# A recommender tower on eight cores: NOT results copied into field rows, remainder terms and biases by DMA, y stored as one row

## The edit

NOT results no longer get masked and added. A slot number is worked out for each field row (its own slot, or slot 0 or 1 where the field is negated), ScalarE loads the six numbers into registers and copies each half row from the slot that its register names. The clears of the rows are gone. The remainder starts from a broadcast load of one bias; two accumulating DMAs add the other, eight accumulating gathers add the fields, and VectorE adds the two NOT terms. The other biases come by one broadcast load in place of a split, four matmuls and four copies at the start; warm-up matmuls go from 10 to 18. The bias block is no longer loaded ahead of the first unit. At the end y is written to column 0 of a cleared block, turned by TensorE, copied to one partition and stored as one row.

```diff
-BIAS_ROW = {"n2": 0, "z": 2}
-BIASES = 4
-LATE_BIAS = {"o1": 0}
-LATE_W3 = 2 * COLS
-LATE_COLS = LATE_W3 + T2
-LATE_AT = AT["n2", 1] + 6
-WARM_UPS, WARM_MORE = 10, 2
-BIAS_IN = 6
-BLO = 64
-BSTACK = BLO + BIAS_IN
-PICK = BIASES * P
+BIAS_AT = {"n2": 0, "o1": H}
+W3_AT = 2 * H
+BIAS_COLS = W3_AT + T2
+BIAS_LOAD_AT, REM_LOAD_AT = 10, 14
+WARM_UPS, WARM_MORE = 18, 2
...
-POOL_FIELDS = [n for n in FIELD_FILLS if FILLS[n].slot in X_HID or (FILLS[n].slot, FILLS[n].k0) == (SECOND[1], 0)]
-DVE_FIELDS = [n for n in FIELD_FILLS if n not in POOL_FIELDS]
...
-BLEND_AT = [AT["n2", 1] - 1] * 2 + [AT["n2", 1]] + [AT["a1", 0] - 1] * 2 + [AT["a1", 0] + 1, AT["a1", 0] + 2]
+PLACE_AT = [AT["n2", 1] - 1] * 4 + [AT["a1", 0] - 1] * 4 + [AT["a1", 0] + d for d in (1, 2, 3, 4)]
+SOURCES_AT = AT["n1", 1]
+REM_AT = (AT["a1", 1] + 2, AT["a1", 1] + 4)
...
-        bias = sb("bias", [P, BIASES, COLS])
-        late = sb("late", [P, LATE_COLS])
+        bias = sb("bias", [P, BIAS_COLS])
...
-                    sp.dma_start(late[:, :], late_bias.to_broadcast([P, LATE_COLS])).then_inc(late_in, 16)
+                if u == BIAS_LOAD_AT:
+                    sp.dma_start(bias[:, :], vectors.to_broadcast([P, BIAS_COLS])).then_inc(bias_in, 16)
+                if u == REM_LOAD_AT:
+                    sp.dma_start(rem[:, :], or_bias.to_broadcast([P, H])).then_inc(rem_set, 16)
                 sp.wait_ge(w_split, u - RAW + 1)
                 load(u)
-            sp.wait_ge(y_ready, 1)
-            sp.dma_start(y_dram, y_sb[:, :]).then_inc(y_out, 16)
+            sp.wait_ge(y_stored, 1)
+            sp.dma_start(y_dram.rearrange("p o -> o p"), y_row[:, :]).then_inc(y_out, 16)
...
-            def clear(dst):
-                pool.memset(dst, 0.0).then_inc(cleared, 1)
-            clear(rem[:, :])
             for c in range(2):
                 gather_not(c)
                 pool.memset(mark[:, c:c + 1], 0.0).then_inc(sent, 1)
-            for s in range(NOTS, SLOTS):
-                clear(rows[:, s, :])
             pool.wait_ge(lists_ready, 3)
             for s in range(NOTS, SLOTS):
-                pool.wait_ge(cleared, s)
                 gather(rows[:, s, :], tables, L_PAIR + s - NOTS, row_in[s])
+            pool.wait_ge(rem_set, 16)
+            for i in range(ANDS):
+                if i:
+                    pool.wait_ge(rem_in, 16 * i)
+                pool.dma_start(rem[:, :], and_bias.to_broadcast([P, H]), accum_op=ALU.add).then_inc(rem_in, 16)
             pool.wait_ge(lists_ready, 4)
-            pool.wait_ge(w_hi, UNPAIRED_FROM + 1)
-            def add_unpaired(f):
-                if f:
-                    pool.wait_ge(rem_in, 16 * f)
+            for f in range(F):
+                pool.wait_ge(rem_in, 16 * (ANDS + f))
                 gather(rem[:, :], tables, L_REST + f, rem_in, ALU.add)
-            add_unpaired(0)
-            steps = 0
-            for m, n in enumerate(POOL_FIELDS):
-                f = FILLS[n]
-                cols = slice(f.k0 * P, f.k0 * P + COLS)
-                pool.wait_ge(row_in[f.slot], 16)
-                pool.wait_ge(not_ready, NOTS * (f.k0 // FB + 1))
-                for k in range(NOTS):
-                    if steps >= 2:
-                        pool.wait_ge(pool_blended, steps - 1)
-                    part = scaled[:, (steps % 2) * COLS:(steps % 2 + 1) * COLS]
-                    pool.tensor_tensor(part, negated[:, k, cols], is_not[:, k, f.slot:f.slot + 1].to_broadcast([P, COLS]),
-                                       ALU.mult).then_inc(pool_scaled, 1)
-                    steps += 1
-                    pool.wait_ge(pool_scaled, steps)
-                    if steps > 1:
-                        pool.wait_ge(pool_blended, steps - 1)
-                    pool.tensor_tensor(rows[:, f.slot, cols], rows[:, f.slot, cols], part, ALU.add).then_inc(pool_blended, 1)
-                add_unpaired(1 + m)
-            for f in range(1 + len(POOL_FIELDS), F):
-                add_unpaired(f)
-            pool.wait_ge(rem_in, 16 * F)
-            pool.wait_ge(fill_done, FIELD_FILLS[-1] + 1)
-            pool.wait_ge(counted, 1)
-            for k in range(NOTS):
-                if k:
-                    pool.wait_ge(rem_steps, k)
-                pool.tensor_tensor(product, negated[:, k, :], left_not[:, k:k + 1].to_broadcast([P, H]),
-                                   ALU.mult).then_inc(rem_scaled, 1)
-                pool.wait_ge(rem_scaled, k + 1)
-                pool.tensor_tensor(rem[:, :], rem[:, :], product, ALU.add).then_inc(rem_steps, 1)
-            pool.wait_ge(rem_steps, NOTS)
-            pool.wait_ge(bias_stored, BIASES)
-            zb = bias[:, BIAS_ROW["z"]:BIAS_ROW["z"] + 2, :].rearrange("p a b -> p (a b)")
-            pool.tensor_tensor(rem[:, :], rem[:, :], zb, ALU.add).then_inc(rem_steps, 1)
...
-                elif n == 2:
-                    pe.wait_ge(bias_stored, BIASES)
...
-                    if n in DVE_FIELDS:
-                        pe.wait_ge(blended, DVE_FIELDS.index(n) + 1)
-                    else:
-                        pe.wait_ge(pool_blended, NOTS * (POOL_FIELDS.index(n) + 1))
+                    pe.wait_ge(placed, FIELD_FILLS.index(n) + 1)
...
-            def broadcast(row):
-                pe.matmul(bias_bank(row)[:, :], bias_sp[:, COLS + row * P:COLS + (row + 1) * P], bias_sp[:, 0:COLS],
-                          start=True, stop=True).then_inc(bias_sent, 1)
...
-            pe.wait_ge(bias_split, 1)
-            for row in range(BIASES):
-                broadcast(row)
...
-                if i == 1:
-                    pe.wait_ge(bias_stored, BIASES)
...
+            pe.wait_ge(y_clear, 1)
+            pe.wait_ge(y_ready, 1)
+            pe.transpose(fill_ps[0][:, 0:P], y_block, ident[:, 0:P]).then_inc(y_turned, 1)
...
+            sources = {}
+            def load_sources():
+                act.wait_ge(src_ready, 1)
+                for s in range(NOTS, SLOTS):
+                    sources[s] = act.value_load(slot_src[0:1, s:s + 1], min_val=0, max_val=SLOTS - 1)
+            def place(m):
+                f = FILLS[FIELD_FILLS[m]]
+                cols = slice(f.k0 * P, f.k0 * P + COLS)
+                act.wait_ge(row_in[f.slot], 16)
+                act.wait_ge(not_ready, NOTS * (f.k0 // FB + 1))
+                act.activation(rows[:, f.slot, cols], rows[:, bass.ds(sources[f.slot], 1), cols].rearrange("p a b -> p (a b)"),
+                               ACT.Copy).then_inc(placed, 1)
...
-            for row in range(BIASES):
-                store_bias(row)
...
+                if u == SOURCES_AT:
+                    load_sources()
+                for m, at in enumerate(PLACE_AT):
+                    if at == u:
+                        place(m)
...
+            act.wait_ge(y_turned, 1)
+            act.activation(y_row[:, :], fill_ps[0][0:1, 0:P], ACT.Copy).then_inc(y_stored, 1)
...
-            def split_bias():
-                dve.wait_ge(bias_in, 16)
-                dve.tensor_copy(bias_sp[:, COLS:COLS + PICK].rearrange("p (r x) -> p r x", x=P),
-                                bias_raw[:, COLS:].unsqueeze(2).to_broadcast([BSTACK, BIASES, P])).then_inc(pick_ready, 1)
-                dve.wait_ge(bias_hi, 1)
-                dve.wait_ge(pick_ready, 1)
-                lo = bias_sp[BLO:BSTACK, 0:COLS]
-                dve.tensor_tensor(lo, bias_raw[BLO:BSTACK, 0:COLS], lo.bitcast(f32), ALU.subtract).then_inc(bias_split, 1)
...
+                slot_no = f_no[:, 0, 0:SLOTS]
+                dve.scalar_tensor_tensor(prod[:, 0, :], tmp[:, :], 0.0, slot_no, ALU.is_equal, ALU.mult).then_inc(setup, 1)
+                steps[0] += 1
+                dve.wait_ge(setup, steps[0])
+                dve.tensor_tensor(slot_src[:, :], prod[:, 0, :], is_not[:, 1, :], ALU.add).then_inc(src_ready, 1)
...
-                    dve.wait_ge(rem_steps, NOTS + 1)
+                    dve.wait_ge(rem_steps, NOTS)
                     add = rem[:, half]
-                elif name in LATE_BIAS:
-                    dve.wait_ge(late_in, 16)
-                    add = late[:, LATE_BIAS[name] + c * COLS:LATE_BIAS[name] + (c + 1) * COLS]
                 else:
-                    dve.wait_ge(bias_stored, BIASES)
-                    add = bias[:, BIAS_ROW[name] + c, :]
+                    dve.wait_ge(bias_in, 16)
+                    add = bias[:, BIAS_AT[name] + c * COLS:BIAS_AT[name] + (c + 1) * COLS]
...
-            def blend(fills):
-                def add_negated(m, k, done):
-                    f = FILLS[DVE_FIELDS[m]]
-                    cols = slice(f.k0 * P, f.k0 * P + COLS)
-                    half = rows[:, f.slot, cols]
-                    dve.scalar_tensor_tensor(half, negated[:, k, cols],
-                                             is_not[:, k, f.slot:f.slot + 1], half, ALU.mult, ALU.add).then_inc(done, 1)
-                for m in fills:
-                    f = FILLS[DVE_FIELDS[m]]
-                    dve.wait_ge(row_in[f.slot], 16)
```

(79 more changed lines are left out.)

## The program it belongs to

```python
# B, F, H = 1024, 8, 1024; e[b, f] is a row of embedding table f
x_not = e[:, not_idx]                                  # fields 2, 3
t = tanh(relu(x_not @ Wn1 + bn1) @ Wn2 + bn2)
iv = e.at[:, not_idx].set(t)                           # NOT results take the fields' places
def pair_fuse(pairs, W1, b1, W2, b2):
    v = concatenate([iv[:, pairs[:, 0]], iv[:, pairs[:, 1]]], -1)
    return relu(v @ W1 + b1) @ W2 + b2
and_out = pair_fuse(and_pairs, Wa1, ba1, Wa2, ba2)     # pairs (0, 1), (2, 3)
or_out = pair_fuse(or_pairs, Wo1, bo1, Wo2, bo2)       # pair (4, 5)
remaining = 1 - processed                              # fields in no pair: 6, 7
z = (and_out.sum(1) + or_out.sum(1) + einsum('bfh,f->bh', iv, remaining)) / count
h = relu(concatenate([z, dense_ctx], 1) @ W_top1 + b_top1)
h = relu(h @ W_top2 + b_top2)
y = h @ W_top3                                         # (1024, 1)
```

## Where the time went without the edit

| | before |
|---|---|
| median of 3 runs | 200.5 us (199.29 to 203.38) |
| the profiled execution's own time | 199.14 us |
| its span on the slowest core | 196.9 us |
| spans of the eight cores | 189.3 to 196.9 us |
| busy: TensorE, VectorE, ScalarE, GpSimd | 83%, 74%, 51%, 40% |

### Profiler output for the unedited kernel

One profiled execution on the slowest core, in us unless ns is written; L12 is line 12 of the kernel. 1 busy time (PEld: TensorE's weight loads), 2 busy tenths in 40 slices (PEclk: granted clock), 3 DMA queues, 4 the chain that ended last, 5 costly groups with the idle time before them and its releaser, 6 DMA issues.

```text
span 196.9 us, 2697 instructions; the slowest of 8 cores (189.3 to 196.9 us)
## 1 busy us (share of the span) xinstructions
PE 163.5 (83%) x1025; PEld 147.3 (75%) x1025; DVE 146.3 (74%) x158; ACT 101.1 (51%) x130; POOL 79.7 (40%) x56
## 2 busy tenths in 40 slices
PE   6549999999969796649999999599999999998000
PEld 5339999988847595649998888599999888896000
DVE  3324896849899999999858998799964999871000
ACT  3534848476526443504469785634436978833000
POOL 2891067004199979999713110799200000000000
PEclk9957999999999999979999999999999999999755
DMA  5999999999994261422575999999699599600000
GB/s 80 291 247 323 282 345 336 325 335 297 314 334 162 72 194 61 141 85 98 201 198 152 305 321 275 345 321 325 189 281 251 175 304 295 230 3 0 0 0 0
DMA packets 13035, 41.81 MB, mean 212 GB/s; under 512 B 2759, under 2 KB 2887, under 8 KB 13022
## 3 DMA queue, kind: packets, MB, share of 16 engines
q1 hardware_dynamic: 10686, 37.43, 59.2%
q0 software_dynamic: 2336, 4.20, 9.0%
HBM read 45.81 MB, written 0.00 MB: 233 GB/s over the span
## 4 chain that ended last, share of the span: by engine, by line
PE 54%; DVE 20%; DMA 10%; issue 6%; ACT 2%; POOL 0%; DVEq 0%; POOLq 0%; ACTq 0%
PE acc_ps L462 10%; PE acc_ps L464 10%; PE acc_ps L463 10%; DVE rows L798 8%; DVE wsp L736 8%; PE acc_ps L538 7%; PE acc_ps L540 7%; PE acc_ps L539 7%; DMA wraw<-units 5%; DMA rows<-tables,lists 3%; PE fill_ps L430 3%; DVE X L753 2%; DMA num_sb<-numbers 1%; ACT wsp L556 1%; DVE rows L777 1%
## 5 line engine op out<-in xcount | busy, mean ns | idle before, releaser
L736 DVE TENSOR_TENSOR wsp<-wraw,wsp 128x1024 fp32r<-128x1024 f32 x69 | 94.4, 1396 | 15.2 <-ACT wsp L556 14.9
L556 ACT ACTIVATE wsp<-wraw 128x1024 fp32r<-128x1024 f32 x69 | 71.8, 1058 | 32.9 <-PE acc_ps L464 17.8
L462 PE MATMUL acc_ps<-X,wsp 128*128 128x256 f32 x192 | 56.5, 294 | 4.8 <-DVE X L753 4.8
L464 PE MATMUL acc_ps<-X,wsp 128*128 128x256 f32 x192 | 55.4, 288 | 0.0
L463 PE MATMUL acc_ps<-X,wsp 128*128 128x256 f32 x192 | 55.4, 288 | 0.0
L538 PE MATMUL acc_ps<-wsp,X 128*128 128x512 f32 (+1 forms) x114 | 43.6, 382 | 0.0
L540 PE MATMUL acc_ps<-wsp,X 128*128 128x512 f32 (+1 forms) x114 | 42.5, 373 | 0.0
L539 PE MATMUL acc_ps<-wsp,X 128*128 128x512 f32 (+1 forms) x114 | 42.5, 373 | 0.0
L462 PEld LDWEIGHTS acc_ps<-X,wsp 128*128 128x128 f32 x192 | 37.8, 197 | 5.6 <-issue 5.6
L463 PEld LDWEIGHTS acc_ps<-X,wsp 128*128 128x128 f32 x192 | 37.9, 198 | 0.1
L464 PEld LDWEIGHTS acc_ps<-X,wsp 128*128 128x128 f32 x192 | 37.9, 197 | 0.0
(11 more groups left out here) (78 smaller groups left out, 96.0 us busy)
## 6 DMA issues: line engine op xcount, KB each, us to landing
wraw<-units SPq DMA_DIRECT2D x69, 512.0 KB, 8.5
late<-late_bias SPq DMA_DIRECT2D x1, 640.0 KB, 14.6
pair<-dense SPq DMA_DIRECT2D x1, 324.0 KB
rows<-tables,lists POOLq DMA_INDIRECT x10, 10.4
staged<-bias_rows SPq DMA_DIRECT2D x1, 141.1 KB
rem<-tables,lists POOLq DMA_INDIRECT x8, 5.9
ident<-ident_in SPq DMA_DIRECT2D x1, 72.0 KB, 5.7
num_sb<-numbers SPq DMA_DIRECT2D x1, 44.0 KB, 2.3
```

What stands on the lines that cost most here:

```text
L462: pe.matmul(out, w[:, 0, :], x[:, :, 0, :], start=first, stop=False)
L464: mm = pe.matmul(out, w[:, 1, :], x[:, :, 0, :], start=False, stop=last)
L556: act.activation(wsp[:, u % SPLIT, 0, :], wraw[:, u % RAW, :], ACT.Copy).then_inc(w_hi, 1)
L736: dve.tensor_tensor(wsp[:, u % SPLIT, 1, :], wraw[:, u % RAW, :], wsp[:, u % SPLIT, 0, :].bitcast(f32), ALU.subtract).then_inc(w_split, 1)
```

## On the chip

Run time went down by 11.0%.

| | before | after |
|---|---|---|
| median of 10 runs | 202.43 us (199.29 to 204.22) | 180.02 us (177.59 to 184.17) |
| the profiled execution's own time | 199.14 us | 180.13 us |
| its span on the slowest core | 196.9 us | 178.3 us |
| spans of the eight cores | 189.3 to 196.9 us | 168.2 to 178.3 us |

The change makes the kernel faster: the ratio is 0.8904, with a 95% interval of 0.883 to 0.8978. Three of the ten runs before are the ones that the prediction had. In some executions of either kernel the cores of one die are granted a lower clock than the others and the time is longer; the ratios leave these out, the medians do not.

The account below looks back on a forecast made before the run. TensorE sets the order wherever fed, but starves at 54 to 88 us behind VectorE's blends and idles at the end during y's store. 200.5 - 9.5 (middle) - 10.6 (end) - 0.4 (start) = 180 us, range 175 to 187.

Parts of the forecast that it names:

- The middle, "minus 9.5 us": NOT to AND, 54 to 88 us: TensorE's 9.2 us of waits go but for 1 us, plus 1.3 us of slow-clock matmuls.
- two waits of TensorE: Between 54 and 88 us, TensorE waits 4.8 us for fills and 4.4 us for blended rows while VectorE blends.
- Two biases are now added by DMA: Middle, the remainder: two biases go ahead of eight chained gathers; a late end might stall VectorE, named a main risk.
- the chain of ten DMA steps: The remainder's two bias and eight gather steps: from about 40 us, ending near 120 us, close to where VectorE wants it.
- The end, "minus 10.6 us": Store of y: 14.3 us landing becomes about 2.5 us as one 512-byte row, with about 1.2 us added before it.
- The rival of the prediction: End and middle: 14.3 us is a store's fixed completion price, late remainder stalls VectorE; about 201 us (0.04 for within 2%).
- The small terms: ScalarE copies of about 0.55 us each, transpose, copy and handovers at the end about 1.2 us, start perhaps 0.4 us less.
- The shorter start: Kernel start: no bias split and no clears, giving perhaps 0.4 us.

## Review

### Why the prediction was right in its time, and wrong in its terms

The prediction said 180 us, 175 to 187, and the kernel took 180.02 us (ratio 0.8904, 0.883 to 0.8978). The main cause of the gain is the one it put first: taking the NOT blends (the masked adds of NOT results into the rows) off VectorE, and the tensor operations off GpSimd, feeds TensorE through the NOT, AND and OR stages. By medians of the eight cores the stretches from the first NOT result to the end of OR fell by 15.8 us (18.4 to 11.9, 44.5 to 38.0, 13.2 to 10.4). With only ScalarE's copies put into the old kernel in place of the blends it took 192.03 us against 204.08 us. The second cause is the store of y as one row: with only that put into the old kernel it took 191.93 us against the same 204.08 us, while the changed kernel with the store of y put back alone took 190.52 us, still about 12 us under the kernel before it (202.43 us). Against both stand the broadcast loads of the biases: the changed kernel without them took 173.56 us, 6.5 us less. The sum came out at 180 because misses of opposite sign cancelled, and that is luck.

- **The middle, "minus 9.5 us": right in kind, too small.** It was summed from two waits of TensorE (4.8 and 4.4 us). The starved stages cost more than the waits that name them. On the core that the prediction read, the way from the first NOT result to the end of OR was 75.7 us. On the same core of the changed kernel without its broadcast loads it is 61.6 us, with TensorE busy all the way: 14.1 us less. Of these, TensorE was idle for 10.4 us, and for 3.7 us its matmuls took longer, some at a lower granted clock (0.96 over the stretch from the second NOT result to the first OR result). The second half of OR took 2.6 us more, and ScalarE waited 3.0 us for weights there.
- **Contention between VectorE and GpSimd: not in the sum.** VectorE's split of a weight unit takes 1.22 us alone and up to 3.43 us beside GpSimd's tensor operations, and the blends had a mean of 1.66 us with a shortest of 0.74 us. The Trainium skill, SBUF — State Buffer, section "SBUF: two separate sides", states that the two share a port pair as an exclusive lock, which a VectorE operation with two SBUF inputs takes too against a GpSimd operation that reads SBUF, and that the other blocks for the whole instruction. This case's traces agree, with the largest split at 1.27 us once GpSimd did no arithmetic.
- **"Two biases are now added by DMA": the risk was seen, but its larger part was looked for in the wrong place.** The prediction feared that the chain of ten DMA steps would end late, near 120 us, and stall VectorE. It began later than the 40 us assumed, at 45 to 52 us, as the broadcast load ahead of it took 22.3 us to land; it ended at 126 to 135 us, and VectorE waited for it on seven cores: 0.5 to 1.6 us on four, 4.7 to 9.4 us on three. Only on one of them was the way from the end of OR to the first z result longer, by some 3 us, and that was not the slowest core. What cost the kernel time was the step it left out: 1.7 MB of broadcast loads in a stretch where the DMA engines are full. The first NOT result came 3.6 us later by the median core and 7 us later on the slowest, TensorE waited 5.7 us there, and without these loads the kernel takes 173.56 us and not 180.02 us.
- **The end, "minus 10.6 us": right for the metric, wrong as reasoned.** The 14.3 us of landing were read from one core as the price of the store. On the other seven cores it was 6.3 to 7.4 us, and the change takes 5 us net from such a core. The metric still moved by 10.5 us when the column was put back into the new kernel (190.52 us against 180.02 us), because three of its eight cores waited 11.4 to 14.1 us, and the slowest core counts. What makes some columns land late was not found; the packets of a late one start as early as the others, 0.8 to 1.1 us after the issue. The rival of the prediction, that the landing is a fixed price of a completion, falls: a row lands with a wait of 0.85 us and a column of 16 elements with 1.0 us. The Trainium skill, DMA: Bandwidth & Descriptors, section "Specifications", states that below 512 bytes a transfer does a read-modify-write; the direction agrees with 4-byte elements against one row of 512 bytes, though 16 such elements cost no more than a row here.
- **The small terms.** A copy of 128x512 took 0.62 us where 0.55 was said, and the transpose and its copy added 0.7 us where 1.2 was said. The shorter start was to give 0.4 us: by the median core the first matmul on weights began at 13.6 us, against 14.5 us before, and on the slowest core of each kernel at 14.9 and 14.5 us. It brought nothing that lasted, as weights came late behind it.

From the end of OR to the last z result the median core took 45.7 us against 46.9 us before, 1 us less; the two cores that took 50.8 us before had a mean granted clock of 0.83 in it.

### What to carry to other kernels

Before a long tail or a long wait enters a sum, read it on every core: the slowest core's page may show an exception, and the metric is a maximum that small spreads feed. Price the bytes that a change moves by the stretch in which they land: 1.7 MB cost 6.5 us where the DMA engines were saturated (that they would cost less where the engines are idle is likely, but no run moved them there). Store results as a few long runs: a transpose and a copy of 0.7 us replaced a wait of 6 to 14 us.

### What the runs showed of the hardware

- A store of 128 elements of 4 bytes from 128 partitions keeps its queue waiting 5.9 to 7.7 us on most cores and 9.1 to 14.1 us on five of the 32 cores profiled with it; 16 such elements take 1.0 us and one row of 512 bytes 0.8 to 0.9 us, on every core. In the kernel before, the column's packets all start within 1.1 us of the issue, and its sixteen completions come singly over the next microseconds.
- A ScalarE copy whose source slot comes from a register takes 615 ns for 128x512, with 46 ns of register work ahead of it; nothing waited for the six register loads.
- The same operation of VectorE on the same tile (two inputs of 128x1024) takes 1.21 to 1.30 us in the kernels where GpSimd does no arithmetic beside it, and up to 3.43 us where it does.
